# Edges sorted within rows only, and a 512-column run merged over the rows, in a graph transformer layer on one core

### Which function is being tuned?

```python
# x, item_feat: [10000, 128]; adj: [10000, 10000]; edge_index: [2, 524288], drawn from 0..32767
x = x + relu(adj @ (item_feat @ W_item.T + b_item) + layernorm(x) @ W_user.T + b_user)
# graph attention over the edges of M = 10000 nodes (segments of dst at or over M fall away, gathers clamp src)
loops = arange(M)
src, dst = concatenate([edge_index[0], loops]), concatenate([edge_index[1], loops])
e     = leaky_relu(a_src[src] + a_dst[dst], 0.2)
ee    = exp(e - segment_max(e, dst)[dst])
alpha = ee / (segment_sum(ee, dst)[dst] + 1e-16)
agg   = segment_sum(h[src] * alpha[:, :, None], dst)
scores = layernorm(agg + b_gat).mean(heads)          # then top 2 of 4 experts, their MLPs, added to x
# then a second graph product weighted by adj, and a layer of 8 experts, top 2
```

### Which lines change?

The edges (two buffers of keys instead of four) are sorted only within each of the 128 rows, and the sorted rows are stored to `d_sorted`. The first 433 columns of each row (apart edges replaced by padding) and 79 columns of self loops form a run of 512 columns, and only this run is merged over the rows, with 14 groups of 4 transposes that stand at fixed places between the products of blocks 6 to 9. The scatter takes the run from SBUF, in one go of 512 columns. The apart edges are read from `d_sorted` in units of 128 columns. The full merge of before now stands in a block `sort_all` behind `first_pass`; its engines loop over it `all_rows` times, which is 1 where some row has more than 433 edges that aren't apart, and else 0.

```diff
+LOGF = 9
+RUN = 1 << LOGF
+LOOPS = NT
+EDGES = RUN - LOOPS
+TURN_UB, TURN_UBS = 6, 4
+TURNS = [divmod(4 + 2 * n, NCH) for n in range(14)]
...
 def prepare
-            nc.gpsimd.iota(s["keys"][:, 3, :], [[-1, ROW]], base=P * ROW - 1, channel_multiplier=-ROW).then_inc(loops_made, 1)
+            nc.gpsimd.iota(s["loops"][:], [[-1, LOOPS]], base=LOOPS - 1, channel_multiplier=LOOPS).then_inc(loops_made, 1)
...
+            step(nc.vector.tensor_reduce(totals[0:1, 3:4], tot_ps[0:1, 2 * P:3 * P], AX.X, ALU.max))
+            step(nc.vector.tensor_scalar(s["all_rows"][:], totals[0:1, 3:4], float(EDGES), None, ALU.is_gt))
...
 def first_pass, TensorE
+            def turn(n):
+                src = R[0] if n % 2 == 0 else R[1]
+                if n % 2 == 0:
+                    pe.wait_ge(unflipped, n // 2 + 1)
+                else:
+                    pe.wait_ge(sorted_step, done_cols[LOGF + 1 + n // 2])
+                pe.wait_ge(turn_free, n + 1)
+                for m in range(4):
+                    ins = nc.tensor.transpose(tp[n % 2][:, m * P:(m + 1) * P], src[:, m * P:(m + 1) * P], s["ident"][:])
+                ins.then_inc(turned, 1)
+
+            def products(ub, turns):
+                for c in range(NCH):
+                    if c in turns:
+                        turn(turns[c])
                     pe.wait_ge(adj_in[c % NBUF], 32 * ub + 16 * (c // NBUF + 1))
...
-            with pe.Fori(0, BEFORE) as ub:
-                products(ub, 0, NCH)
-            for pair in range(3):
-                for v in range(2):
-                    k = 13 + 2 * pair + v
-                    ub = BEFORE + 2 * pair + v
-                    pe.wait_ge(unflipped, k - 12)
-                    turn(K[0], 16 * (k - 13))
-                    products(ub, 0, CUT)
-                    pe.wait_ge(sorted_step, done_cols[k])
-                    turn(K[1], 16 * (k - 13) + 8)
-                    products(ub, CUT, NCH)
...
+            with pe.Fori(0, TURN_UB) as ub:
+                products(ub, {})
+            for v in range(TURN_UBS):
+                products(TURN_UB + v, {c: n for n, (of, c) in enumerate(TURNS) if of == v})
+            with pe.Fori(TURN_UB + TURN_UBS, NUB) as ub:
+                products(ub, {})
 def first_pass, VectorE
+            at = 0
+            for k in range(1, LOGR + 1):
+                for b in reversed(range(k)):
+                    stage(K[at], K[1 - at], b, k if k < LOGR else None, LOGR)
+                    at = 1 - at
+            dve.sem_inc(rows_sorted, 1)
+            done(nc.vector.tensor_scalar(R[1][:, 0:EDGES], K[0][:, 0:EDGES], as_float(APART_KEY), as_float(PAD_KEY),
+                                         ALU.is_ge, ALU.mult))
+            done(nc.vector.tensor_tensor(R[0][:, 0:EDGES], R[1][:, 0:EDGES], K[0][:, 0:EDGES], ALU.max))
+            done(nc.vector.tensor_copy(R[0][:, EDGES:RUN], s["loops"][:].bitcast(F32)))
+            done(nc.vector.tensor_scalar(R[1], R[0], s["sign"][:, 0:1], None, ALU.mult))
...
+            for k in levels:
+                dve.wait_ge(turn_free, 2 + 2 * (k - LOGF - 1) + 1)
+                at = 1 if (k - LOGP) % 2 == 0 else 2
+                for b in reversed(range(LOGP, k)):
+                    stage(R[at], R[3 - at], b - LOGF if b >= LOGF else b, k - LOGF if k < LOGF + LOGP else None, LOGF)
+                    at = 3 - at
+                dve.wait_ge(turn_free, 2 + 2 * (k - LOGF - 1) + 2)
+                at = 2
+                for b in reversed(range(LOGP)):
+                    stage(R[at], R[2 - at], b, None, LOGF)
+                    at = 2 - at
+            dve.sem_inc(run_sorted, 1)
 def first_pass, GpSimd
+            pool.wait_ge(rows_sorted, 1)
+            pool.dma_start(sorted_dram[:, 0:ROW], KI[0]).then_inc(sorted_stored, 16)
+            pool.wait_ge(run_sorted, 1)
+            pool.dma_start(rows_dram[:, 0:RUN], R[0].bitcast(I32)).then_inc(run_stored, 16)
+            pool.wait_ge(run_stored, 32)
+            pool.dma_start(nxt[0:P - 1, :], rows_dram[1:P, 0:1], allow_slow_non_contiguous=True).then_inc(next_in, 16)
+            pool.wait_ge(place_made, 1)
+            pool.wait_ge(ends_ready, 1)
+            for j in range(RUN):
+                pool.indirect_dma_start(s["end_id"], bass.IndirectOffsetOnAxis(ap=target[:, j:j + 1], axis=0),
+                                        place[:, j:j + 1], None, bounds_check=N - 1, oob_is_err=False).then_inc(ends_stored, 16)
+            pool.wait_ge(ends_stored, RUN * 16)
+            pool.wait_ge(sorted_stored, 32)
+def sort_all(nc, shared, sorted_dram, keys_dram, rows_dram):
...
+        @block.vector
+        def _(dve):
+            times = dve.value_load(s["all_rows"][0:1, 0:1], min_val=0, max_val=1)
...
+            with dve.Fori(0, times) as _:
...
 def attend
-            each = act.value_load(s["apart_each"][0:1, 0:1], min_val=1, max_val=CHMAX + 1)
+            each = act.value_load(s["unit_each"][0:1, 0:1], min_val=1, max_val=UNITS + 2)
...
-                            act.dma_start(apart[:], by_chunk[bass.ds(first, P), :]).then_inc(apart_in, 16)
+                            act.dma_start(apart[:], sorted_dram[:, bass.ds(first * CH, CH)]).then_inc(apart_in, 16)
...
 def layer_kernel
             prepare(nc, shared, a["x_t"], a["item_t"], a["edges"], a["w_item_t"], a["b_item"], y0_dram)
-            first_pass(nc, shared, a["adj_t"], a["w_user_t"], a["b_user"], y0_dram, r_dram, keys_dram, rows_dram, sums_dram)
+            first_pass(nc, shared, a["adj_t"], a["w_user_t"], a["b_user"], y0_dram, r_dram, rows_dram, sorted_dram, sums_dram)
+        sort_all(nc, shared, sorted_dram, keys_dram, rows_dram)
+        clear_semaphores(nc, shared)
```

More of the change, by code:

```diff
@@ L1 @@
+import struct
 import concourse.bass as bass
@@ L51 @@
 CHMAX = (E + N) // (P * CH) + 1
+CHFAST = RUN // CH
+PAD_KEY = KEY_BASE | DST_FIELD << DST_SHIFT
+APART_KEY = KEY_BASE | APART << DST_SHIFT
 RMAX = CHMAX * CH
@@ L216, in _ @@
             pe.wait_ge(counted, 1)
-            nc.tensor.matmul(tot_ps[:, 0:2], s["ones"][:], count[:, 8:10], start=True, stop=True).then_inc(total_ready, 1)
+            nc.tensor.matmul(tot_ps[:, 0:2], s["ones"][:], count[:, 8:10], start=True, stop=True)
+            nc.tensor.transpose(tot_ps[0:1, P:2 * P], count[:, 8:9], s["ident"][:])
+            nc.tensor.transpose(tot_ps[0:1, 2 * P:3 * P], count[:, 9:10], s["ident"][:]).then_inc(total_ready, 1)
             pe.wait_ge(weights_in, 32)
@@ L276, in step @@
                 dve.wait_ge(key_step, steps[0])
-            dst, src, apart, loops = (s["keys"][:, n, :] for n in range(4))
+            dst, src, apart, loops = s["keys"][:, 0, :], s["keys"][:, 1, :], flag_plane[:], s["loops"][:]
+            loop_pad = s["loop_pad"][:]
             flags = apart.bitcast(F32)
@@ new lines, in _ @@
+            step(nc.vector.tensor_tensor(totals[0:1, 2:3], totals[0:1, 2:3], bounds[:, 2:3], ALU.mult))
+            step(nc.vector.tensor_scalar(totals[0:1, 2:3], totals[0:1, 2:3], float(CHFAST), None, ALU.add))
+            step(nc.vector.tensor_copy(s["chunks"][:], totals[0:1, 2:3]))
+            step(nc.vector.tensor_copy(unit_i[:, 0:2], bounds[:, 0:2]))
+            step(nc.vector.tensor_scalar(unit_i[:, 0:2], unit_i[:, 0:2], 7, None, ALU.logical_shift_right))
+            step(nc.vector.tensor_copy(s["unit_first"][:], unit_i[:, 1:2]))
@@ new lines, in _ @@
+            step(nc.vector.tensor_tensor(bounds[:, 3:4], unit_i[:, 0:1], unit_i[:, 1:2], ALU.subtract))
+            step(nc.vector.tensor_scalar(bounds[:, 3:4], bounds[:, 3:4], 1.0, None, ALU.add))
+            step(nc.vector.reciprocal(totals[0:1, 3:4], totals[0:1, 2:3]))
+            step(nc.vector.tensor_tensor(unit_i[:, 2:3], bounds[:, 3:4], totals[0:1, 3:4], ALU.mult))
+            step(nc.vector.tensor_scalar(s["unit_each"][:], unit_i[:, 2:3], 1, None, ALU.add))
+            step(nc.vector.tensor_tensor(s["unit_all"][:], s["unit_each"][:], s["chunks"][:], ALU.mult))
@@ L322, in _ @@
             dve.wait_ge(consts, 1)
-            step(nc.vector.tensor_tensor(s["row_first"][:], part_i[:], s["chunks"][:], ALU.mult))
+            step(nc.vector.tensor_tensor(s["row_first"][:], part_i[:], s["chunks_all"][:], ALU.mult))
             for r in range(LOGP):
@@ L342, in first_pass @@
         b_u = sb("f_b_user", [P, 1])
[L343 to L350, removed]
+        run = sb("f_run", [P, 3, RUN])
+        pads = sb("f_pads", [P, CH], I32)
+        nxt = sb("f_nxt", [P, 1], I32)
+        dst = sb("f_dst", [P, RUN + 1], I32)
+        same = sb("f_same", [P, RUN], I32)
+        target = sb("f_target", [P, RUN], I32)
+        place = sb("f_place", [P, RUN], I32)
         blank = sb("f_blank", [P, BLANK])
         acc = pb("f_acc", [P, 512])
-        tp = [pb(f"f_tp{n}", [P, 512]) for n in range(4)]
+        tp = [pb(f"f_tp{n}", [P, 512]) for n in range(2)]
         adj_in = [sem(f"f_adj_in{n}") for n in range(NBUF)]
@@ L364, in first_pass @@
         turned, turn_free = sem("f_turned"), sem("f_turn_free")
```

(369 more changed lines are left out.)

97 lines of the change are left out of this document (35 added, 62 removed).

### Where does the old version spend its time?

The page is one execution under the profiler, slowest core; times in us unless marked ns, Lnnn a source line. Parts: engine busy times, 40 slices in busy tenths (PEclk is TensorE's granted clock), DMA queues, the critical chain, the costliest instruction groups (busy, mean ns, idle before and its releaser), DMA issues. The chain is left out here.

```text
span 6394.6 us, 40968 instructions
## 1 busy us (share of the span) xinstructions
PE 4505.6 (70%) x12075; PEld 2102.7 (33%) x12075; DVE 3917.9 (61%) x3433; ACT 2957.4 (46%) x2085; POOL 1266.5 (20%) x1254
## 2 busy tenths in 40 slices
PE   7873987799992141111129968889988898889888
PEld 3431444444441021111104333333333333333333
DVE  4698778890000117555523367878778777878785
ACT  5000111100000020000013379999999999999995
POOL 0100000006677428777520000000000000000000
PEclk7786998899996555555569989999999999999999
DMA  2793665568880101111013244444444444444441
GB/s 82 321 429 145 250 228 200 202 264 341 303 303 24 65 11 20 17 21 21 19 32 81 59 166 163 163 162 159 155 164 162 160 154 157 170 153 162 159 162 37
DMA packets 151728, 966.86 MB, mean 151 GB/s; under 512 B 43116, under 2 KB 70114, under 8 KB 80242
## 3 DMA queue, kind: packets, MB, share of 16 engines
q1 hardware_dynamic: 96870, 871.94, 37.7%
q0 software_dynamic: 47024, 83.10, 4.2%
q10 hardware_dynamic: 7776, 11.10, 0.5%
HBM read 879.10 MB, written 86.90 MB: 151 GB/s over the span
## 5 line engine op out<-in xcount | busy, mean ns | idle before, releaser
L1672 PE MATMUL m_acc<-m_adj,m_msg 128*128 128x500 f32 x3160 | 1540.5, 640 | 339.8 <-DVE m_adj L1843 337.7
L429 PE MATMUL f_acc<-f_adj,h_items 128*128 128x500 f32 x3160 | 1334.4, 583 | 36.7 <-DMA f_b_user<-b_user 18.3
L1843 DVE SCALAR_TENSOR_TENSOR m_adj<-m_adj,y 128x2500 f32<-128x2500 f32 x320 | 872.4, 2726 | 265.2 <-ACT y L1744 263.6
L1672 PEld LDWEIGHTS m_acc<-m_adj,m_msg 128*128 128x128 f32 x3160 | 641.7, 209 | 1195.0 <-issue 774.9
L1836 DVE SCALAR_TENSOR_TENSOR y<-y 128x2500 f32<-128x2500 f32 x320 | 871.7, 2724 | 16.8 <-ACT y L1739 8.0
L429 PEld LDWEIGHTS f_acc<-f_adj,h_items 128*128 128x128 f32 x3160 | 598.2, 190 | 761.2 <-issue 727.8
L1734 ACT ACTIVATE y<-m_adj,tiny 128x2500 f32<-128x2500 f32 x320 | 748.8, 2340 | 0.7
L1744 ACT ACTIVATE y<-y,minus 128x2500 f32<-128x2500 f32 x320 | 747.8, 2337 | 1.3 <-DVE y L1836 1.3
L1739 ACT ACTIVATE y<-y 128x2500 f32<-128x2500 f32 x320 | 718.4, 2245 | 0.1
L530 DVE TENSOR_TENSOR keys<-keys 128x1024 f32<-128x1024 f32 (+1 forms) x346 | 548.0, 1584 | 269.1 <-ACT keys L499 113.0
L932 POOL DMA_INDIRECT a_got<-d_table,a_index x512 | 605.8, 1183 | 161.2 <-issue 155.7
(11 more groups left out here) (312 smaller groups left out, 3837.9 us busy)
## 6 DMA issues: line engine op xcount, KB each, us to landing
m_adj<-adj_t SPq DMA_DIRECT2D x300, 1250.0 KB, 5.3
f_adj<-adj_t SPq DMA_DIRECT2D x180, 2000.0 KB
d_sums<-f_blank POOLq DMA_DIRECT2D x48, 1056.0 KB, 167.7
f_adj<-adj_t SPq DMA_DIRECT2D x20, 1750.0 KB
e_spread<-d_gates SPq DMA_DIRECT2D x80, 250.0 KB, 5.4
m_adj<-adj_t SPq DMA_DIRECT2D x20, 1000.0 KB, 4.7
d_end_id<-f_place,f_target POOLq DMA_INDIRECT x512
a_got<-d_table,a_index POOLq DMA_INDIRECT x512, 2.4
```

The costliest lines, as they stand in the source:

```text
L429: ins = nc.tensor.matmul(acc[:, 0:UB], s["h"][:, c * CT + k, :], adj[:, c % NBUF, k * UB:(k + 1) * UB], start=(c == 0 and k == 0), stop=False)
L1672: ins = nc.tensor.matmul(acc[:, 0:UB], msg[:, c * MT + k, :], adj[:, c % MBUF, k * UB:(k + 1) * UB], start=(c == 0 and k == 0), stop=(c * ...
L1843: nc.vector.scalar_tensor_tensor(out=r, in0=r, scalar=1.0, in1=v[:, 0:n], op0=ALU.is_lt, op1=ALU.mult).then_inc(weighted, 1)
```

### How long did it take before?

| | us |
|---|---|
| time, median of 3 runs | 6396.75 (6396.62 to 6397.44) |
| span of the profiled execution | 6394.6 |
| PE busy | 4505.6 (70%) |
| DVE (VectorE) busy | 3917.9 (61%) |
| ACT (ScalarE) busy | 2957.4 (46%) |
| POOL (GpSimd) busy | 1266.5 (20%) |

### What happened to the run time?

Run time went up by 16.7%.

The changed kernel takes 7466.03 us (7463.18 to 7466.3, 4 runs) against 6396.68 us: a ratio of 1.1672, 95% interval 1.1656 to 1.1689. It is 1069 us slower, where 532 us less were forecast. The profiled execution has a span of 7464.7 us.

The account below looks back on a forecast made before the run. The prediction took the chain of sort, scatters and norm as the bound, passing to TensorE's products once the sort shrinks; products to 1637 plus about 13 us start the norm 532 us earlier, giving 5865 us, range 5830 to 5930.

Parts of the forecast that it names:

- one empty block: Between the last product and the norm: with the last store and semaphore clearing about 13 us, an estimate.
- The way to a slower time that the prediction named: Behind the products: one row over 433 edges makes full merge and scatter run serially, about 850 plus 750 us; slower 0.12.
- The sum of the forecast gain: Ahead of the norm: scatters end about 1610, products near 1637, norm starts at 1650 instead of 2182, 532 us less.
- Nothing else moved much: Rest of the kernel: attend keeps 4 chunks and 3 counting rounds each, so little else changes; no size given.

### Why was the prediction wrong?

The main cause of the slowdown: the full merge, which was meant as a fallback, runs in every execution, because its loop over a count of 0 runs its body once. With the loops replaced by branches on the same flag and the same limit the kernel takes 5847.46 us; with the loops it takes 7466.03 us. With the flag held at 0 and the loops kept it took 7468.35 us.

- **The step that failed** is that a loop with the count 0 costs next to nothing. The prediction priced the merge block as "one empty block", part of about 13 us, and let the full merge run only where a row held over 433 edges (not counting apart edges). The block took 1630 us (1628 to 3258) although no row exceeds 433: with branches it is skipped at that limit, and taken at a limit of 400 (7461.08 us). In the changed kernel's trace the loop's only comparison on VectorE comes at 3251.0, behind the body. For a block that is really skipped the term was right: with the loops replaced by branches it is 12.7 us from the end of the last product to the norm's first load.
- **The way to a slower time that the prediction named** had nearly the right price and the wrong condition. It said that the full merge and scatter would run serially behind the products, 850 plus 750 us, about 7450 us in all (on top of its 5865 us they make 7465), if some row was too full. The merge took 839 us, the second set of scatters 687, the rest of the block 104 (mostly twelve sort steps done once more), and the time was 7466. That it came so close is partly luck: the two terms were 74 us too high together, and the 104 us weren't in them. But the cause was the loop, not the data, so it was no matter of chance in the edges at all: 12% was given to what happens in every execution. Nor does 12% follow for the condition itself. With the prediction's own figures (381 edges expected in a row, standard deviation about 19, 128 rows), 433 lies 2.7 standard deviations up, and the chance that at least one row exceeds it is about 0.3 (an estimate that takes the rows as independent and normally distributed). That no row did was the luckier case.
- **The sum of the forecast gain held.** It put the end of the merged run at 885, the scatters at 905 to 1610 and the end of the products at 1637, so that the bound passes from the sort to the products. Measured in the changed kernel: 877, 888 to 1567 (679 us, where 704 were forecast), and 1625. With the block skipped the norm's loads started at 1638.8, forecast 1650, and the time was 5847 us, forecast 5865. With the block left out the time was 5842.6 us. The bound did pass to the products: the last scatter ends some 58 us ahead of them. One number of the prediction was wrong without touching the sum: it speaks of 532,480 keys, but the edges are 524,288, and with the 10,000 self loops 534,288.
- **Nothing else moved much**, as forecast: from the norm's first load to the end it is 4207.0 us in the changed kernel, 4212.1 us in the one before, and `attend`, now with its apart edges read from the rows, took 810.0 us against 810.9.

Could the failed step have been seen beforehand? In part. The trace of the kernel before already showed a loop with its test behind the body: the one over the chunks of sorted keys (line 596 on VectorE), whose count is known only at run time and was 4. Its register is set at 1430.9, no comparison stands ahead of the first turn, and the first of four comes at 1648.2, behind that turn (VectorE's queue, ns min/median/max, first and last start in us):

```profile
L596 DVEq COMPARE_BRANCH  x4: 50/56/75, 1648.2 to 2180.1; - x4
L596 DVEq MOVE  x1: 36/36/36, 1430.9 to 1430.9; - x1
```

That count is declared as at least 1, so these rows alone left open what a loop does whose count may be 0.

So the saving is real, 547 us with the block skipped (5847.46 us, against 6394.56 for the kernel before on the same chip), and 1619 us, about three times as much, were added by work whose result nobody needed.

### What carries over to other kernels?

A fallback behind a run-time count is only free if the generated code tests the count before the body: read the order of branch, body and comparison, or hold the flag at 0 and look for the body's instructions in the trace. Where a change adds a path that "doesn't run", put its full price into the range until the test ahead of it has been seen. And a slow case that was priced for one reason should be asked for its other reasons: here the same path was entered without the condition that was being weighed.

### What did the runs show of the hardware?

Skipping a block isn't quite free. The norm's first load starts at 1638.79 us with the branches that skip and at 1632.71 with the call left out, 6.1 us apart. Of these, 5.3 us lie in the skipped block (1629.3 to 1634.6), and about 0.4 each ahead of it and in the clearing of semaphores behind it. Loading the flag takes about 0.5 us on each engine. The compare-and-branch takes 45 to 69 ns on SyncE, ScalarE, GpSimd and VectorE, but 3922 ns on TensorE (its queue is PEldq here), and the block ends 0.4 us behind that:

```profile
L694 PEldq COMPARE_BRANCH  x1: 3922/3922/3922, 1630.3 to 1630.3; - x1
```

With the limit of 400, where the same branch goes on into its body, it took 75 ns:

```profile
L694 PEldq COMPARE_BRANCH  x1: 75/75/75, 1628.0 to 1628.0; - x1
```

On VectorE and GpSimd, too, the next instruction behind the skip comes late, 3.5 and 2.7 us after the comparison. So most of the 6.1 us is the jump over the body and not the test. One execution shows this, and why the jump takes so long stays open. The Trainium skill, page "Advanced Engine Details and Errata", section "Control Flow Timing", gives about 108 ns for a compare-and-branch. Every comparison named here took less than that, except TensorE's skip, which took some 36 times as long.

The merge took about the same time alone (839 us, 1698 to 2537) as it had beside the products in the kernel before (849 us, from its first operation on ScalarE at 580.5 to its last on VectorE at 1429.8). A transpose on TensorE was slower when nothing else kept the engine busy: a median of 418 ns at a granted clock of 0.55 (that is mostly the lower level, 1.2 GHz) against 307 ns at 0.91 beside the products. It made no visible difference: VectorE was busy for 691 us of the 839, against 692 before, and waited 143.5 us for ScalarE's copies of the transposes, against 153.9 before.
